# Query and key projections issued in pairs on half the rows each, with another order of pieces, in a two-layer transformer kernel

## The chip, the cores and the metric

The kernel runs on one core of one Trainium2 chip. The metric is the device time of one launch in microseconds (us). PE is TensorE, ACT is ScalarE, DVE is VectorE, POOL is GpSimd, and SP issues most of the DMAs. The profiled execution is one launch, recorded by the hardware profiler.

## The reference

Two transformer layers on x of shape (8, 512, 128), float32. Each layer is attention and then a mixture of experts, both with a layer norm in front and a residual. Layer 0 attention has 16 heads of 8 and works from two latents of 64 values:

```
ct_q  = x @ Wd_q_w  + Wd_q_b           # (.., 64)
query = ct_q @ Wu_q_w + Wu_q_b + rope(ct_q @ Wq_r_w + Wq_r_b)
ct_kv = x @ Wd_kv_w + Wd_kv_b          # (.., 64)
key   = ct_kv @ Wu_k_w + Wu_k_b + rope(x @ Wk_r_w + Wk_r_b)
value = ct_kv @ Wu_v_w + Wu_v_b
attn  = softmax(query @ key.T / 12)    # all positions
out   = (attn @ value) @ Wo_w + Wo_b
```

Its experts are 8 routed (top 2) and 2 shared ones, each silu(x w1) * (x w3) @ w2. Layer 1 attention is causal with ternary weights, 16 query heads and 4 key and value heads; its experts are 6 routed (top 2) and 1 shared.

## The kernel before

The work is cut into sixteen items: 8 batch elements in layer 0, then 8 in layer 1. An item passes four stages, each one slot later than the one before: prepare (norm, projections, query and key layout), rounds (scores, exponentials, values), gather (out projection, norm, router) and experts. So slot n prepares item n, runs the rounds of item n-1, gathers item n-2 and computes the experts of item n-3. Slot 0 has nothing but a prepare; slots 1 to 16 have rounds; slot 17 holds the last gather and the experts of the last two items.

A slot is divided into 32 halves. In an even half PE issues the scores of one round (four matmuls, each on 32 rows of the array, into banks 0 to 3), in an odd half the values of the round before (four matmuls of 32 columns). ACT computes one exponential of 128x1024 in each half; the scores of the next round can only be issued when the exponentials of this round have read the banks. Everything else is a piece with a name, placed by hand in a half: the tables `PLAN` (slots 3 to 7 use entry 0 of prepare, gather and experts, slots 11 to 15 entry 1) and `SPECIAL` (slots 0, 1, 2, 8, 9, 10, 16, 17). Every engine walks the same list in order and does its own part of each piece, so a piece binds the order of an engine, not its time. Scores or values come first in a half, then its pieces.

All pieces share two PSUM banks, `AB` (5) and `BB` (6). `USES` says which of them a piece takes. Before PE writes a bank it waits until the piece before has read it (`free`, counted by `a_read` and `b_read`). An expert piece `x` is six matmuls of float16 on both banks, then for the expert two before it a product with `down` into bank `YB`. DVE copies the bank of the values to `o_sb` after every fourth round (`copy_heads`, L793), and the first values of the next group wait for it.

In a prepare of layer 0, `a_turn` transposes the normed x, ACT makes `xnT`, `a_latent` makes both latents as one tile `ctT`: rows 0 to 63 hold the query latent, rows 64 to 127 the key and value latent. `a_rope_k` projects xnT twice (L1273, L1274). Then come `a_key` (L1277), `a_value` (L1281), `a_rope_q` (L1288, L1289) and `a_query` (L1292). Each is issued over all 128 rows, and the weight tile has 64 rows of zeros:

```
wide = lambda a, low: cat([a, zeros] if low else [zeros, a], 0)
```

DVE adds biases, multiplies by cos and sin (`rope_parts`, L639 and L642, into `ropeA` and `ropeB`), and sums (`rope_sum`, L648 and L651). `a_split_k` and `a_split_q` make float16 high and low parts on ACT (L513) and DVE (L705). SP writes them to DRAM (`k_rows`, `q_rows`) and reads them back as `k_st` and `q_st` (L379, L400), for which the scores of the next slot wait. SP issues everything in one order: keys, then the next x, then queries. In slot 1 DVE also splits the expert weights (`w_split`) and makes the ternary weights (`w_ternary`).

Of the kernel before, what the change touches and what calls it, by code (L numbers as in the profile page):

```python
# [23 lines left out]
ALU = mybir.AluOpType  # L24
# [41 lines left out]
        {4: "w_split", 24: "w_ternary", 29: "w_turn"},),  # L66
# [6 lines left out]
    gather=(  # L73
        {0: "f_out01", 3: "f_out23", 5: "f_turn", 6: "f_project", 7: "f_stats", 10: "f_norm", 13: "f_split",
         24: "f_logits f_scores", 26: "f_choose0 f_choose1", 30: "f_choose2", 31: "f_gates"},
        {1: "f_out01", 2: "f_out23", 4: "f_turn f_rms f_project", 6: "f_stats f_norm", 22: "f_split",
         26: "f_logits f_scores f_choose0 f_choose1", 28: "f_choose2", 31: "f_gates"}),
# [4 lines left out]
SPECIAL = {  # L82
    0: {0: "a_stats a_norm a_turn a_latent a_rope_k a_key a_rope_q a_split_k a_query a_split_q a_value a_norms a_peak "
           "a_flag a_shift"},
    1: {0: "a_stats", 1: "a_norm a_turn", 4: "w_split", 8: "a_latent a_rope_k a_key", 9: "a_split_k a_value",
        12: "a_rope_q", 14: "a_query", 24: "w_ternary", 25: "a_split_q", 27: "a_norms", 29: "w_turn a_peak",
        31: "a_flag a_shift"},
    2: {0: "f_out01 f_out23", 1: "a_stats f_turn", 2: "f_project", 3: "f_stats", 4: "f_norm", 5: "a_norm",
        9: "a_turn a_latent a_rope_k", 11: "a_key", 13: "a_split_k", 14: "a_value", 17: "f_split",
        19: "a_rope_q a_query", 23: "a_split_q f_logits", 24: "f_scores", 25: "a_norms", 27: "a_peak",  # L90
        28: "f_choose0", 30: "a_flag", 31: "a_shift f_choose1 f_choose2 f_gates"},
    BATCH: {0: "x", 2: "f_out01", 3: "a_stats", 4: "f_out23", 5: "a_norm f_turn", 6: "f_project f_stats",
        7: "a_turn a_qkv", 8: "f_norm x", 9: "f_split", 13: "a_square a_rms a_rope", 14: "f_logits", 16: "x",
        17: "f_scores", 19: "f_choose0 f_choose1", 21: "x x x", 22: "a_gain", 23: "x", 25: "f_choose2",
        26: "a_transpose a_split_k", 28: "a_split_q x x", 29: "x", 30: "x_last", 31: "a_shift f_gates"},
    BATCH + 1: {1: "f_out01 f_out23", 3: "a_stats", 4: "a_norm f_turn", 5: "f_project f_stats", 7: "x", 10: "x",
        11: "f_norm", 13: "a_turn a_qkv f_split", 15: "f_logits", 16: "a_square x", 18: "a_rms a_rope",
# [12 lines left out]
    2 * BATCH + 2: {}}  # L110

USES = dict(f_out01="AB", f_out23="AB", f_turn="A", f_project="B", f_split="A", f_logits="B", f_gates="B", x="AB", a_turn="B",
            a_latent="A", a_rope_k="AB", a_key="A", a_value="B", a_rope_q="AB", a_query="A", a_norms="AB", a_peak="A", a_qkv="AB",
            a_transpose="AB", w_turn="A")


# [1322 lines left out]
```

## Time and profile before

| | us |
|---|---|
| median of 3 runs | 1022.67 (1019.36 to 1023.46) |
| the profiled execution | 1019.74 |
| its span | 1017.8 |
| PE busy | 884.5 (87%) |
| DVE busy | 698.1 (69%) |
| ACT busy | 566.7 (56%) |
| mean granted TensorE clock | 0.971 |

The span is from the first to the last instruction; what lies around it is 1.9 us. A granted clock of 1.0 is 2.4 GHz, of 0.5 is 1.2 GHz. Busy PE counts a matmul from its start to its modelled end, so neighbours overlap.

### The profile page before, as it was taken

How to read it: one execution, taken by the hardware profiler on the slowest of the kernel's cores; microseconds unless marked ns; L12 is line 12 of the kernel's file. 1: busy time of each engine (PE TensorE's matmuls, PEld its weight loads, DVE VectorE, ACT ScalarE, POOL GpSimd, SP SyncE). 2: the span in 40 equal slices, each digit the busy share in tenths (PEclk: the TensorE clock that was granted, in tenths of full speed). 3: DMA queues.
4: the chain of work that ended last, by engine and by line, in shares of the span. 5: the costliest groups of instructions: out<-in, count | busy, mean ns of one | idle time of the engine just before them, and what ended most of it. 6: DMA issues, size and time to landing. Idle time of an engine off the chain costs nothing. (4 is left out here: it accounts for less than half of the span.)

```text
span 1017.8 us, 18136 instructions
## 1 busy us (share of the span) xinstructions
PE 884.5 (87%) x6643; PEld 432.7 (43%) x6651; DVE 698.1 (69%) x2088; ACT 566.7 (56%) x833; POOL 159.3 (16%) x132
## 2 busy tenths in 40 slices
PE   7587889999899998998888988888888889899965
PEld 2122234434334353343454544545454545354543
DVE  4765476676665766658657677677878696867576
ACT  1475866566665765657646345365656555454511
POOL 1100001203112031120211201120212111112110
PEclk8699999999999999999999979999999999999999
DMA  6220222221222122212040501204050504031200
GB/s 238 68 62 22 65 102 83 75 65 38 95 63 78 55 67 94 58 38 83 16 162 1 177 2 57 101 8 150 2 157 1 157 1 124 34 87 60 74 1 23
DMA packets 51735, 72.36 MB, mean 71 GB/s; under 512 B 3284, under 2 KB 49148, under 8 KB 49340
## 3 DMA queue, kind: packets, MB, share of 16 engines
q1 hardware_dynamic: 51356, 69.71, 21.3%
q10 hardware_dynamic: 288, 1.45, 0.4%
q8 instruction: 55, 0.90, 0.4%
q14 instruction: 36, 0.29, 0.1%
HBM read 53.90 MB, written 17.26 MB: 70 GB/s over the span
## 5 line engine op out<-in xcount | busy, mean ns | idle before, releaser
L482 ACT ACTIVATE prob<-ps 128x1024 f32<-128x1024 f32 (+3 forms) x512 | 422.0, 863 | 228.1 <-PE ps L1076 114.8
L1091 PE MATMUL ps<-prob,vals 128*32 128x512 f32 (+3 forms) x2048 | 236.7, 534 | 7.8 <-DVE o_sb L793 6.5
L893 DVE SCALAR_TENSOR_TENSOR work<-work,ps 128x512 f32<-128x512 f32 x136 | 93.4, 687 | 99.2 <-ACT work L537 98.4
L1070 PE MATMUL ps<-q_st,k_st 32*128 32x512 f16 (+3 forms) x1024 | 120.6, 349 | 36.8 <-ACT prob L482 29.1
L537 ACT ACTIVATE work<-ps 128x512 f32<-128x512 f32 x136 | 81.3, 597 | 125.2 <-PE ps L1214 123.5
L1235 PEld LDWEIGHTS ps<-down,work 128*128 128x128 f32 x1088 | 141.3, 194 | 19.2 <-issue 3.0
L1235 PE MATMUL ps<-down,work 128*128 128x128 f32 x1088 | 144.5, 278 | 0.9 <-POOL work L450 0.9
L1212 PE MATMUL ps<-f_hi,up_hi 128*128 128x512 f16 x272 | 105.9, 389 | 21.3 <-DVE x_mix L824 10.4
L450 POOL TENSOR_TENSOR work<-work 128x512 f32<-128x512 f32 x56 | 74.0, 1321 | 313.7 <-DVE work L899 296.4
L1070 PEld LDWEIGHTS ps<-q_st,k_st 32*128 32x128 f16 x1024 | 33.9, 91 | 186.9 <-ACT prob L482 124.6
L450 POOL TENSOR_TENSOR work<-work,gate_cols 128x512 f32<-128x512 f32 x50 | 65.4, 1308 | 265.8 <-DVE work L899 265.8
L1213 PE MATMUL ps<-f_lo,up_hi 128*128 128x512 f16 x272 | 104.6, 385 | 0.0
L1214 PE MATMUL ps<-f_hi,up_lo 128*128 128x512 f16 x272 | 104.3, 384 | 0.0
L899 DVE SCALAR_TENSOR_TENSOR work<-work,ps 128x512 f32<-128x512 f32 x136 | 93.6, 688 | 14.8 <-PE ps L1214 2.3
L1091 PEld LDWEIGHTS ps<-prob,vals 128*32 128x32 f32 x2048 | 42.3, 109 | 57.7 <-issue 33.7
L1212 PEld LDWEIGHTS ps<-f_hi,up_hi 128*128 128x128 f16 x272 | 26.5, 97 | 91.8 <-issue 17.7
L793 DVE COPY o_sb<-ps 128x512 f32<-128x512 f32 x64 | 44.0, 688 | 21.1 <-PE ps L1091 20.9
L1076 PE MATMUL ps<-identb,future 128*128 128x128 bf16 x512 | 51.5, 224 | 0.0
L1188 PE MATMUL ps<-first,o_sb 128*128 128x128 f32 x256 | 35.5, 283 | 9.7 <-DVE o_sb L793 4.5
L437 POOL TENSOR_TENSOR x_att<-x_in,second 128x512 f32<-128x512 f32 x8 | 12.4, 1553 | 197.0 <-DVE x_mix L820 107.9
L1214 PEld LDWEIGHTS ps<-f_hi,up_lo 128*128 128x128 f16 x272 | 26.9, 99 | 33.0 <-issue 1.4
L1076 PEld LDWEIGHTS ps<-identb,future 128*128 128x128 bf16 x512 | 29.2, 98 | 19.2 <-issue 13.3
(178 smaller groups left out, 934.5 us busy)
## 6 DMA issues: line engine op xcount, KB each, us to landing
k_st<-k_rows SPq DMA_DIRECT2D x16, 512.0 KB, 4.0
q_st<-q_rows SPq DMA_DIRECT2D x16, 512.0 KB, 3.9
work<-g_rows SPq DMA_DIRECT2D x4, 2048.0 KB, 7.7
gate_cols<-g_rows SPq DMA_DIRECT2D x4, 2048.0 KB, 7.6
work<-g_rows SPq DMA_DIRECT2D x4, 1536.0 KB, 6.6
gate_cols<-g_rows SPq DMA_DIRECT2D x3, 1536.0 KB, 6.6
k_rows<-khi SPq DMA_DIRECT2D x32, 128.0 KB, 2.4
q_rows<-qhi SPq DMA_DIRECT2D x32, 128.0 KB, 3.3
```

The source lines that it names most:

```text
L450: nc.gpsimd.tensor_tensor(v[:, k % 4, :], v[:, k % 4, :], gate_cols[part(i, "experts")][:, e, :], ALU.mult).then_inc(sems["v_gated"], 1)
L482: A(prob[:, j % 3, 2 * half:2 * half + 2, q0:SEQ], ps[:, 2 * half:2 * half + 2, q0:SEQ], ACT.Exp, scale=SCORE_SCALE[layer]).then_inc(sems[ ...
L537: A(th[:, k % 2, :], ps[:, AB, :], ACT.Tanh, scale=0.5 / WS).then_inc(sems["tanh_made"], 1)
L893: V.scalar_tensor_tensor(u[:, k % 2, :], th[:, k % 2, :], 1.0, ps[:, AB, :], ALU.add, ALU.mult).then_inc(a_read, 1)
L899: V.scalar_tensor_tensor(v[:, k % 4, :], u[:, k % 2, :], 0.5 / (WS * WS), ps[:, BB, :], ALU.mult, ALU.mult).then_inc(b_read, 1)
L1070: last = mm(ps[:, hh, q0:SEQ], k_st[head, own, g, kb * P:(kb + 1) * P], q_st[head, own, g, q0:SEQ], start=True, stop=not layer)
L1076: last = mm(ps[:, hh, q0:q0 + P], future[:], identb[:], start=False, stop=True)
L1091: last = mm(ps[32 * hh:32 * hh + 32, OB, q0:SEQ], vh, prob[:, j % 3, hh, q0:SEQ], start=kb == 0, stop=kb == NT - 1)
L1212: mm(ps[:, bank, :], hi, f_hi[n][:], start=True, stop=False)
L1213: mm(ps[:, bank, :], hi, f_lo[n][:], start=False, stop=False)
L1214: mm(ps[:, bank, :], lo, f_hi[n][:], start=False, stop=True).then_inc(full, 1)
L1235: done = mm(ps[:, LAST_BANKS[k] if whole else YB, b * P:(b + 1) * P], v[:, k % 4, b * P:(b + 1) * P], down[:, n * P:(n + 1) * P], start=wh ...
```

## The change

Three things are changed.

The four pieces behind the latents become three, and their matmuls use 64 rows of the array instead of 128. `a_key` now issues the key product on rows 64 to 127 into bank A, and directly behind it the first rope product of the query on rows 0 to 63 into bank B. `a_value` issues the second rope product of the query on rows 0 to 63 into bank B, and then the four value products on rows 64 to 127 into bank A. `a_query` is alone, on rows 0 to 63. `a_rope_q` is gone.

On DVE, `a_key` sums the key and then does the cosine part of the query's rope, `a_value` does the sine part and then the values. The same instructions are issued as before, in another order.

All placements in `PLAN` and `SPECIAL` are new.

```diff
     prepare=(
-        {2: "a_stats", 5: "a_norm", 8: "a_turn", 9: "a_latent", 11: "a_rope_k", 12: "a_key",
-         13: "a_split_k a_value", 15: "a_rope_q a_query", 19: "a_split_q", 21: "a_norms", 24: "a_peak",
-         27: "a_flag", 31: "a_shift"},
-        {1: "a_stats", 5: "a_norm", 7: "a_turn", 8: "a_qkv", 10: "a_square a_rms", 13: "a_rope a_gain",
-         20: "a_transpose a_split_k", 21: "a_split_q", 31: "a_shift"}),
+        {3: "a_stats", 5: "a_norm", 10: "a_turn", 13: "a_latent", 15: "a_rope_k", 16: "a_key", 17: "a_split_k",
+         22: "a_value", 24: "a_query", 25: "a_split_q", 27: "a_norms", 29: "a_peak a_flag", 31: "a_shift"},
+        {1: "a_stats", 6: "a_norm", 8: "a_turn a_qkv", 11: "a_square a_rms", 13: "a_rope", 17: "a_gain",
+         21: "a_transpose a_split_k a_split_q a_shift"}),
     gather=(
-        {0: "f_out01", 3: "f_out23", 5: "f_turn", 6: "f_project", 7: "f_stats", 10: "f_norm", 13: "f_split",
-         24: "f_logits f_scores", 26: "f_choose0 f_choose1", 30: "f_choose2", 31: "f_gates"},
+        {1: "f_out01", 4: "f_out23", 7: "f_turn", 9: "f_project", 10: "f_stats", 13: "f_norm", 18: "f_split",
+         19: "f_logits", 23: "f_scores", 27: "f_choose0", 29: "f_choose1 f_choose2", 31: "f_gates"},
...
     experts=(
-        {0: "x", 6: "x", 17: "x", 18: "x x", 23: "x x", 24: "x", 26: "x", 29: "x", 31: "x_last"},
-        {4: "x", 5: "x", 8: "x", 12: "x", 18: "x", 24: "x", 25: "x", 30: "x_last"}))
+        {2: "x", 10: "x", 15: "x", 17: "x", 19: "x x x x", 20: "x", 25: "x", 29: "x_last"},
+        {6: "x", 8: "x", 9: "x", 11: "x", 17: "x", 22: "x", 25: "x", 30: "x_last"}))
...
-    1: {0: "a_stats", 1: "a_norm a_turn", 4: "w_split", 8: "a_latent a_rope_k a_key", 9: "a_split_k a_value",
-        12: "a_rope_q", 14: "a_query", 24: "w_ternary", 25: "a_split_q", 27: "a_norms", 29: "w_turn a_peak",
-        31: "a_flag a_shift"},
+    1: {0: "a_stats a_norm a_turn a_latent a_rope_k", 2: "a_key", 3: "a_split_k", 4: "a_value", 6: "a_query",
+        8: "a_split_q", 9: "a_norms", 10: "a_peak", 11: "w_split", 12: "a_flag", 23: "a_shift", 24: "w_ternary",
+        26: "w_turn"},
+    2: {1: "f_out01", 5: "f_out23", 7: "f_turn f_project", 10: "f_stats", 13: "a_stats a_norm",
+        17: "a_turn a_latent f_norm", 19: "a_rope_k f_split", 21: "f_logits", 23: "a_key f_scores",
+        25: "a_split_k a_value a_query a_split_q", 26: "a_norms a_peak", 27: "f_choose0", 28: "f_choose1",
+        30: "f_choose2 f_gates", 31: "a_flag a_shift"},
+    BATCH: {0: "f_out01 x x x x x x", 1: "x", 2: "a_stats", 3: "f_out23", 6: "f_turn", 7: "a_norm f_project",
+        8: "f_stats", 9: "a_turn x x", 10: "a_qkv", 11: "a_square a_rms", 12: "x", 14: "a_rope", 16: "x_last",
...
-    2 * BATCH: {0: "f_out01", 2: "f_out23 x", 3: "f_turn", 4: "f_rms", 5: "f_project", 7: "x", 8: "x x x", 10: "x",
-        13: "f_stats", 16: "f_norm x", 17: "f_split", 19: "f_logits f_scores f_choose0", 24: "f_choose1",
-        25: "f_choose2 x_last", 27: "f_gates x+", 30: "x+"},
+    2 * BATCH: {0: "f_out01", 1: "f_out23", 3: "f_turn f_rms", 5: "x", 8: "f_project", 10: "x", 12: "f_stats",
+        15: "f_norm", 17: "x", 19: "f_split", 21: "x", 22: "f_logits", 23: "f_scores f_choose0 x", 24: "x",
+        28: "f_choose1 f_choose2 x", 29: "f_gates", 30: "x_last"},
+    2 * BATCH + 1: {0: "f_out01", 1: "f_out23 f_turn f_rms", 2: "f_project", 3: "x", 4: "x", 5: "x", 6: "x x", 7: "x",
+        8: "f_stats f_norm", 9: "x", 10: "f_split f_logits f_scores f_choose0 f_choose1 f_choose2 x_last",
+        11: "x+", 12: "x+", 13: "x+", 14: "x+ x+ x+", 15: "x+ x_last+"},
...
                                 elif name == "a_key":
+                                    mm(ps[:, home(i, name, AB), :], w_ckv[64:P, 0, :], ctT[64:P, :], start=True, stop=True)\
+                                        .then_inc(a_full, 1)
+                                    mm(ps[:, home(i, name, BB), :], w_q[0:64, 1, :], ctT[0:64, :], start=True, stop=True)\
+                                        .then_inc(b_full, 1)
                                 elif name == "a_value":
+                                    mm(ps[:, home(i, name, BB), :], w_q[0:64, 2, :], ctT[0:64, :], start=True, stop=True)\
+                                        .then_inc(b_full, 1)
+                                    for b in range(NT):
+                                        last = mm(ps[:, home(i, name, AB), b * P:(b + 1) * P], ctT[64:P, b * P:(b + 1) * P],
+                                                  w_ckv[64:P, 1, :], start=True, stop=True)
```

Slot 17 computes the experts of two items: its own as `x`, and as `x+` those of the last item, whose slot 18 is empty. Of the seven `x` pieces of slot 17's item, the tables before had two in slot 16 (`27: x+` and `30: x+`) and five in slot 17, where the list began with `0: "x", 1: "f_out01 x x"`. The new tables have all seven in slot 17, behind `f_project`.

## Rows read from the trace of the kernel before

**Rows 1.** The page, busy time: engine, us, share, instructions.

```profile
PE 884.5 (87%) x6643; PEld 432.7 (43%) x6651; DVE 698.1 (69%) x2088; ACT 566.7 (56%) x833; POOL 159.3 (16%) x132
```

**Rows 2.** Busy time by slot: stretch, length, PE, PEld, DVE, ACT, POOL, clock, DMA.

```profile
0.00:36.29 36.29, 19.29 (x53) 7.89 (x55) 18.43 (x67) 5.29 (x8) 4.26 (x11) 0.77 0.62 214
36.29:83.43 47.14, 39.39 (x227) 9.78 (x229) 30.72 (x80) 33.84 (x38) 3.39 (x1) 0.89 0.16 45
83.43:132.57 49.14, 39.36 (x271) 13.04 (x269) 26.23 (x88) 35.24 (x42) 1.27 (x1) 1.00 0.15 44
132.57:197.33 64.76, 60.61 (x408) 27.23 (x409) 43.04 (x120) 41.10 (x52) 11.88 (x9) 1.00 0.20 67
...
456.28:520.75 64.47, 55.76 (x402) 26.50 (x399) 42.36 (x127) 40.77 (x55) 10.77 (x9) 1.00 0.22 70
520.75:582.38 61.63, 54.96 (x463) 30.34 (x463) 43.30 (x127) 31.26 (x55) 10.77 (x9) 0.97 0.31 108
582.38:647.06 64.68, 57.60 (x466) 32.10 (x463) 44.91 (x136) 31.01 (x55) 10.76 (x9) 0.92 0.19 60
647.06:700.46 53.40, 47.39 (x424) 26.12 (x420) 41.18 (x129) 29.51 (x52) 8.70 (x7) 0.97 0.16 48
700.46:752.21 51.75, 45.72 (x421) 25.33 (x421) 41.09 (x129) 29.56 (x53) 8.70 (x7) 1.00 0.25 78
...
912.22:959.82 47.60, 45.40 (x414) 23.93 (x414) 30.30 (x95) 27.39 (x46) 7.63 (x6) 1.00 0.19 57
959.82:1017.78 57.96, 36.39 (x229) 24.69 (x228) 41.05 (x125) 8.58 (x15) 7.58 (x6) 0.93 0.08 29
```

**Rows 3.** Timeline of PE in slot 3: start, length, line, form, count, [idle before].

```profile
153.34 1.13 PE L1277 MATMUL ps<-ctT,first 128*128 128x512 f32 x2 [0.28 <-DVE ropeA L639]
154.40 1.07 PE L1091 MATMUL ps<-prob,vals 128*32 128x512 f32 x8
155.39 1.16 PE L1281 MATMUL ps<-first,ctT 128*128 128x128 f32 x8
156.39 0.60 PE L1111 MATMUL ps<-first,f_xn 128*128 128x128 f32 x4
...
158.77 1.12 PE L1288 MATMUL ps<-ctT,second 128*128 128x512 f32 x2 [0.46 <-DVE f_lo L832]
159.73 1.02 PE L1289 MATMUL ps<-ctT,second 128*128 128x512 f32 x2
160.74 1.12 PE L1292 MATMUL ps<-ctT,second 128*128 128x512 f32 x2
161.80 0.40 PE L1070 MATMUL ps<-q_st,k_st 32*128 32x512 f16 x4
```

**Rows 4.** Timeline of PE in slot 3, waits at its two ends.

```profile
137.31 0.39 PE L1070 MATMUL ps<-q_st,k_st 32*128 32x512 f16 x2 [0.64 <-ACT prob L482]
...
194.04 0.38 PE L1220 MATMUL ps<-first,gate 128*32 128x128 f32 x2 [0.96 <-DVE gate L880]
```

**Rows 5.** Groups of instructions in slot 3: count | busy us, mean ns | idle before.

```profile
L482 ACT ACTIVATE prob<-ps 128x1024 f32<-128x1024 f32 x32 | 31.5, 1024 | 13.4 <-PE ps L1070 13.4
```

**Rows 6.** SP's queue in slot 3, and the page's median landing of `q_st`.

```profile
171.10 1.17 SPq L393 DMA_DIRECT2D q_rows<-qhi  x2
174.65 0.36 SPq L400 DMA_DIRECT2D q_st<-q_rows  x1
...
q_st<-q_rows SPq DMA_DIRECT2D x16, 512.0 KB, 3.9
```

**Rows 7.** Timeline of PE in slot 10, at the lower clock.

```profile
586.08 1.93 PE L1188 MATMUL ps<-first,o_sb 128*128 128x128 f32 x8 [1.51 <-DVE y_tok L800]
```

**Rows 8.** Timeline of PE in slot 1: values behind the copy of the heads.

```profile
74.15 1.89 PE L1091 MATMUL ps<-prob,vals 128*32 128x512 f32 x5 [1.87 <-DVE o_sb L793]
```

**Rows 9.** Timeline of DVE in slot 17: first expert of the last item, last additions.

```profile
991.48 0.68 DVE L893 SCALAR_TENSOR_TENSOR work<-work,ps 128x512 f32<-128x512 f32 x1
...
1007.27 7.27 DVE L914 SCALAR_TENSOR_TENSOR x_mix<-ps,gate,x_mix 128x128 f32<-128x128 f32 x24
```

More of the change, by code:

```diff
@@ L78 @@
+        {0: "f_out01", 1: "f_out23", 4: "f_turn", 5: "f_rms f_project", 8: "f_stats f_norm", 23: "f_split",
+         27: "f_logits f_scores f_choose0", 28: "f_choose1", 29: "f_choose2", 31: "f_gates"}),
     experts=(
-        {0: "x", 6: "x", 17: "x", 18: "x x", 23: "x x", 24: "x", 26: "x", 29: "x", 31: "x_last"},
-        {4: "x", 5: "x", 8: "x", 12: "x", 18: "x", 24: "x", 25: "x", 30: "x_last"}))
+        {2: "x", 10: "x", 15: "x", 17: "x", 19: "x x x x", 20: "x", 25: "x", 29: "x_last"},
+        {6: "x", 8: "x", 9: "x", 11: "x", 17: "x", 22: "x", 25: "x", 30: "x_last"}))
@@ L82 @@
 SPECIAL = {
-    0: {0: "a_stats a_norm a_turn a_latent a_rope_k a_key a_rope_q a_split_k a_query a_split_q a_value a_norms a_peak "
+    0: {0: "a_stats a_norm a_turn a_latent a_rope_k a_key a_value a_split_k a_query a_split_q a_norms a_peak "
            "a_flag a_shift"},
-    1: {0: "a_stats", 1: "a_norm a_turn", 4: "w_split", 8: "a_latent a_rope_k a_key", 9: "a_split_k a_value",
-        12: "a_rope_q", 14: "a_query", 24: "w_ternary", 25: "a_split_q", 27: "a_norms", 29: "w_turn a_peak",
-        31: "a_flag a_shift"},
@@ L88 @@
[L88 to L95, printed above, removed]
@@ new lines @@
+    BATCH + 1: {0: "f_out01 x x", 2: "a_stats", 3: "f_out23", 4: "a_norm", 5: "f_turn", 7: "f_project",
+        9: "a_turn f_stats", 10: "a_qkv f_norm", 16: "a_square a_rms a_rope x", 18: "f_split",
+        20: "a_gain x x x x", 22: "a_transpose a_split_k a_split_q", 23: "a_shift x", 24: "f_logits",
+        25: "f_scores x", 26: "x", 27: "f_choose0 f_choose1", 28: "x_last", 31: "f_choose2 f_gates"},
+    BATCH + 2: {1: "f_out01 f_out23", 3: "f_turn", 6: "a_stats f_rms", 8: "a_norm x", 10: "f_project f_stats",
+        11: "a_turn a_qkv a_square x", 12: "a_rms", 14: "x", 15: "x", 16: "a_rope x", 19: "a_gain", 20: "f_norm",
+        21: "a_transpose a_split_k a_split_q", 23: "f_split", 24: "a_shift x x x x x",
+        26: "f_logits f_scores f_choose0", 27: "x_last", 28: "f_choose1", 31: "f_choose2 f_gates"},
@@ L110 @@
     2 * BATCH + 2: {}}
 USES = dict(f_out01="AB", f_out23="AB", f_turn="A", f_project="B", f_split="A", f_logits="B", f_gates="B", x="AB", a_turn="B",
-            a_latent="A", a_rope_k="AB", a_key="A", a_value="B", a_rope_q="AB", a_query="A", a_norms="AB", a_peak="A", a_qkv="AB",
+            a_latent="A", a_rope_k="AB", a_key="AB", a_value="AB", a_query="A", a_norms="AB", a_peak="A", a_qkv="AB",
             a_transpose="AB", w_turn="A")
@@ L125 @@
 LAST_BANKS = (YB, 0, 1, 2, 3, OB, AB)
-SPARE = dict(a_key={AB: 0}, a_value={BB: 1}, a_rope_q={AB: 2, BB: 3}, a_query={AB: OB})
+SPARE = dict(a_key={AB: 0, BB: 1}, a_value={AB: 2, BB: 3}, a_query={AB: OB})
 HEAD_C, F_C, A_C, O_C = (0, 80), (80, 84), (84, 88), (88, 92)
@@ L1275, in _ @@
                                 elif name == "a_key":
-                                    free(i, name)
-                                    mm(ps[:, home(i, name, AB), :], w_ckv[:, 0, :], ctT[:], start=True, stop=True).then_inc(a_full, 1)
-                                elif name == "a_value":
-                                    free(i, name)
-                                    for b in range(NT):
-                                        last = mm(ps[:, home(i, name, BB), b * P:(b + 1) * P], tile(ctT, b), w_ckv[:, 1, :],
-                                                  start=True, stop=True)
-                                    last.then_inc(b_full, 1)
-                                elif name == "a_rope_q":
                                     if numbers[i] == 0:
```

51 lines of the change are left out of this document (20 added, 31 removed).

## The prediction

> **What bounds the kernel now.** I read the page first, then the busy time of each slot, then PE's timeline in one slot, and last the places where PE or ACT waits. On the page PE is the busiest engine, far ahead of DVE and ACT [rows 1]. That average hides four regimes [rows 2]. Slots 3 to 7 last 64.76 us each (one row stands for five alike), and PE is busy for 60.61 of them: PE sets their length, and only 4.15 us of idle time can be won by placing pieces better. Slots 1 and 2 have few expert pieces; they last 47.14 and 49.14 us with PE idle for 7.7 and 9.8, and it is ACT's exponentials and chains of small DVE steps that PE waits for. Slots 8 to 10 last 64.47, 61.63 and 64.68 us with 6.7 to 8.7 us of idle PE, and slots 11 to 15 have 51.75 us (slot 12) with 6.0 idle and DVE busy for 41.09. Slot 17 (57.96 us) is a chain: PE is busy for 36.39 only.
>
> **Part 1, the pairs.** Before, in slot 3, the key product takes 1.06 us (from 153.34 to 154.40), the four value products 1.00 (155.39 to 156.39), the two rope products of the query 1.97 (158.77 to 160.74), the query product 1.06 (160.74 to 161.80) [rows 3]. Together 5.09. A float32 product is two passes (x2 in the rows) and all 128 rows of the array are streamed, half of them against zeros. After: pair one costs what one product costs, 1.06, if its halves run side by side; pair two the same, since the 1.00 of the values hides behind the second rope product; the query stays at 1.06. Sum 3.18, so 1.9 us less PE time in each slot. The trace has no float32 pair on 64 rows. The nearest row is that of the values of a round: four float32 products of 32 columns, eight passes in all, are out of the way 0.99 us after they start (154.40 to 155.39) [rows 3], so the passes of different products do run at once where they sit in different parts of the array; the four scores on 32 rows each span 0.40 together [rows 3]. I take full overlap. The bounds are this 1.9 us and nothing at all.
>
> TensorE: Matmul & The Clock Gate (the Trainium skill, section on packing small matmuls) says the opposite for the order of starts: matmuls begin and end strictly in program order. By that rule the second pass of the first product goes ahead of the first pass of the second, a pair is three passes long, and the slot wins about half as much; the eight passes of the values row would need five passes of time, and they take two.
>
> A change between the ways the array is divided costs little here: the key product, which is followed by values, takes 1.06 us, the first rope product, which is followed by its like, 0.96 (158.77 to 159.73) [rows 3], so 0.10 each. The three new pieces have scores, values or experts on both sides, as three of the old ones had, so at most three more changes, 0.3 us a slot; I book 0. TensorEngine Tiling (the Trainium skill, key properties) says that such a change drains the engine; the 0.10 agrees, and by it the sum would stay within those 0.3.
>
> Where does the 1.9 count? In slots 3 to 7, where PE is the bound: 5 x 1.9 = 9.5 us. In slots 1 and 2 I book it in part 4. On DVE and ACT nothing is saved: the same instructions run.
>
> **Part 2, the order in slots 3 to 7.** ACT needs 31.5 us for 32 exponentials, 2.0 a round [rows 5]; a round in which PE has less work than this makes PE wait. Scores and values are about 1.4 of it [rows 3]. Before, PE waited at both ends of the slot: 0.64 us for an exponential in the second round of scores, because `x` and its tanh had been put ahead of it, and 0.96 for the gates at the end [rows 4]. The new order has no `x` in the first two halves, so the first wait shrinks, and so do the waits for the output banks there; I book 1.7 won. Against that it gathers four `x` in half 19 and leaves thin rounds: round 0 (scores and `f_out01`, about 1.4), round 3 (`f_turn`, with a copy on ACT), round 6 (`a_latent`, again a copy on ACT) and round 13 (norms). Each falls 0.1 to 0.6 short of what ACT needs, together about 0.7 lost. The choice of experts still ends just before the gates, so that wait stays. Net 1.0 less idle, 4.15 to about 3.1: 5 x 1.0 = 5. The bounds: no idle time removed or 2 us more of it a slot (slot 2 shows 9.8 where rounds are thin), or 2.5 removed.
>
> The query is split at half 25, not 19. From the first write of `qhi` to the read of `q_st` is 3.55 us (171.10 to 174.65), and 3.9 to land [rows 6], 7.5 in all. Behind half 25 PE still has four values, three scores, `a_norms`, `x_last` and the gates, over 10 us. So SP's queue (the next x and the keys are well ahead) hides it. Without that cover each slot would start up to 2 us late.
>
> **Part 3, slots 8 to 17.** Slot 10 runs 8% short of full clock [rows 2]; half clock for twice that share is 10.3 us at 1.2 GHz, and eight output transposes take 1.93 us there [rows 7]. It follows an opening where PE waits for DVE again and again. The new list opens slot 10 in a similar way but with a shorter wait chain; most of the 5.1 us should come back, I book 5. Slot 8 now puts seven `x` at the front and its splits at half 20; its 8.7 us of idle PE should fall by 2. Slot 9 has its `x` at the two ends and a DVE chain of norms between them; I book 1.5 of its 6.7. Slots 11 to 15: the same work with `f_out01` and `f_turn` earlier, and the splits in the same place; the idle 6.0 is made of DVE chains (the bank of `f_project` is free only when the norm is done), which stay. I book 0, between 1 us lost and 1 won a slot. Slot 11 lasts 53.40 at clock 0.97 where slot 12 lasts 51.75 at 1.00 [rows 2]: a short stretch at half clock costs 1.65.
>
> The end gets longer. What an `x` costs PE follows from slots 2 and 3: 60.61 less 39.36 busy, for ten of them and the small rest of the same stages, 2.1 us each [rows 2]. Slot 16 loses two `x`, but it was filled by them (45.40 busy of 47.60) [rows 2], and its next thin rounds wait for ACT and for `f_project`'s norm: +1. In slot 17 seven `x` instead of five stand ahead of the last item's experts, whose first DVE step came 31.66 us after the slot's start (959.82 to 991.48) [rows 2, 9]. From there all is fixed, with 7.27 us of additions at the end [rows 9]. Two more `x` ahead of it cost 2 x 2.1 = 4.2, and the output chain, now in front, meets fewer of them: +4.
>
> **Part 4, slots 0 to 2.** In slot 0 DVE does the values ahead of the key's low part, and SP sends the queries after the keys, so `q_st` is later by one DVE step of this size, 0.7 (L893: 0.68) [rows 9]. In slot 1 `w_split` moves from half 4 to 11. DVE is then held by it and by `w_ternary` until near the end, with copies of the heads queued behind both; PE waited 1.87 us for such a copy already [rows 8]. The projections, put in front, are faster. These cancel. Slot 2 splits keys and queries at the same half 25, which strings their DMAs one behind the other; that ends about when the slot ends. I book +1 for the three.
>
> **The sum.** -9.5 -5 -8.5 +5 +1 = -17. Against the profiled execution (1019.74: span 1017.8 and 1.9 around it) this is 1002.7. The median of the runs shown is 2.9 higher, which gives 1005.7. I forecast 1004, between the two.
>
> **The rivals.**
> - Half an overlap: a pair is three passes long, 1.4 to 1.5 us. That saves 1.0 a slot instead of 1.9 and gives 1009. For it speaks that a product's two passes are issued together; against it, the row of the values. 0.12.
> - No overlap: the pairs do not do what they are for. The order alone is left: 1004 + 9.5 = 1013, up to 1019 with more array changes. 0.06.
> - The order removes more idle time than I book: 2.5 a slot in slots 3 to 7 and 1 in slots 11 to 15: 1004 - 7.5 - 5 = 991. That pieces are moved apart in nearly every slot speaks for it; the four `x` in one half speak against. 0.14.
> - Slower: the clock. Thin rounds and waits at a slot's opening let the clock fall to half, as in slots 10 and 11. Each short stretch costs 1.65 us, one like slot 10's 5.1. If it came in all thirteen slots from 3 to 15, 13 x 1.65 = 21 would take back the gain (1025); with three long ones among them it is 1035. It decides from about ten short or four long ones. For it: round 0 to 3 are thinner than before. Against: the mean clock was 1.00 in slots 2, 3 and 8 in spite of their waits [rows 2]. 0.10.
> - Late DMAs: keys and queries of slot 2, or queries of slots 3 to 7, land after the slot's end; 1 to 2 us in six slots, 1012. 0.06.
>
> The forecast itself has 0.52, with a range of its own from 996 to 1011. The measurement tells 0.5%, some 5 us, from no change, so faster is below 1017.6. Faster: 0.51 of the forecast, the half overlap (0.11), the larger gain (0.14) and 0.05 of no overlap and late DMAs: 0.81. Same: the other 0.07 of those two, 0.02 of forecast and half overlap, 0.01 of the clock: 0.10. Slower: the clock in all other forms: 0.09. The range must reach from near the larger gain to the edge of no overlap: 989 to 1019.
>
> **What would show it.** L1277's successors in slot 3: the two products of `a_key` start within 0.05 us of each other and the next matmul comes 1.1 us after them (a half overlap shows 1.5, none 2.0). Slots 3 to 7 last about 61.8 us, PE idle for about 3.1. Slot 10 is below 60 us with clock near 1.0. Slot 17 lasts about 62 us. The prediction is wrong if slots 3 to 7 stay above 63.5 us, if the clock is at half in many slots, or if scores at a slot's start wait for the DMA of `q_st`.

## The result: a little faster, less than half of the forecast

The changed kernel takes 1012.26 us (median of 17 runs, 1008.49 to 1017.54) against 1019.36 us (17 runs, 1015.38 to 1023.46) of the kernel before on the same chip: a ratio of 0.9934, with a 95% interval from 0.9914 to 0.9954. It is 7.1 us faster. The forecast was 17 us less in the sum, and 1004. The profiled execution has a span of 1007.8 against 1017.8, and it is this 10.0 that can be divided among the slots.

The busy line of the page of the changed kernel, beside [rows 1]:

```profile
PE 867.0 (86%) x6643; PEld 422.8 (42%) x6651; DVE 689.8 (68%) x2066; ACT 569.1 (56%) x833; POOL 156.3 (16%) x132
```

PE is busy 17.5 us less, but the span fell by 10.0 only: the difference is new idle time. VectorE has 22 instructions fewer, most of them in slots 8 and 10, where the new tables let two groups of its small `rs` steps run as one. So "the same instructions run" holds for the pieces of the pairs, but not for the whole. The busy time by slot of the changed kernel, in the columns of [rows 2] (length, PE, PEld, DVE, ACT, POOL, clock, DMA share, GB/s):

```profile
0.00:33.57 33.57, 15.91 (x53) 6.28 (x55) 18.94 (x69) 5.29 (x8) 4.26 (x11) 0.82 0.67 231
33.57:85.15 51.58, 41.53 (x226) 10.47 (x228) 29.20 (x78) 34.23 (x38) 1.26 (x1) 0.78 0.15 41
85.15:135.47 50.32, 38.90 (x271) 12.50 (x269) 26.32 (x88) 35.23 (x42) 1.28 (x1) 0.93 0.14 43
135.47:199.14 63.67, 58.82 (x411) 26.55 (x409) 42.30 (x120) 41.45 (x52) 11.43 (x9) 1.00 0.20 67
453.81:519.01 65.20, 56.80 (x402) 26.53 (x399) 41.71 (x117) 40.95 (x55) 11.22 (x9) 1.00 0.21 70
519.01:577.57 58.56, 52.39 (x462) 29.70 (x463) 41.53 (x126) 30.98 (x55) 10.77 (x9) 1.00 0.24 78
577.57:638.65 61.08, 52.99 (x464) 29.72 (x464) 43.75 (x124) 31.28 (x56) 11.31 (x9) 1.00 0.23 74
638.65:691.86 53.21, 46.34 (x421) 25.22 (x420) 40.89 (x129) 29.55 (x53) 8.76 (x7) 1.00 0.25 76
...
945.23:1007.79 62.56, 40.43 (x240) 25.87 (x240) 43.41 (x128) 9.77 (x17) 7.62 (x6) 0.89 0.11 36
```

Slots 12 to 16 are left out of this fence, and one row stands for slots 3 to 7. Beside [rows 2], each group of slots against its term in the sum:

| slots | forecast | measured | lengths |
|---|---|---|---|
| 0 to 2 | +1 | +2.9 | end at 135.47, before at 132.57 |
| 3 to 7 | -14.5 | -5.4 | 5 x (63.67 - 64.75) |
| 8 to 10 | -8.5 | -5.9 | 184.84, before 190.78 |
| 11 to 15 | 0 | -3.1 | 262.06, before 265.16 |
| 16 and 17 | +5 | +1.5 | 107.08, before 105.56 |

Slots 3 to 7 are the miss. PE is busy there for 58.82 us instead of 60.61, 1.8 less, close to the 1.9 of the forecast. But idle time, which the new order was to lower from 4.15 to 3.1, rose to 4.85.

The pairs do run side by side. PE's timeline of the changed kernel in slot 4 (start, length, engine, line), first the key pair, then the starts of the value pair:

```profile
224.91 0.67 PE L1277 MATMUL ps<-ctT,first 64*128 64x512 f32 x1 [0.21 <-DVE work L896]
224.92 0.69 PE L1279 MATMUL ps<-ctT,second 64*128 64x512 f32 x1
225.42 0.59 PE L1277 MATMUL ps<-ctT,first 64*128 64x512 f32 x1
225.45 0.59 PE L1279 MATMUL ps<-ctT,second 64*128 64x512 f32 x1
225.97 1.06 PE L1089 MATMUL ps<-prob,vals 128*32 128x512 f32 x8
...
246.24 0.69 PE L1283 MATMUL ps<-ctT,second 64*128 64x512 f32 x1
246.25 0.71 PE L1286 MATMUL ps<-first,ctT 64*128 64x128 f32 x4
...
247.33 1.07 PE L1089 MATMUL ps<-prob,vals 128*32 128x512 f32 x8
```

The two first passes start 0.01 us apart, the two second passes 0.03, and the next matmul comes 1.06 us after the start (1.09 at the value pair): two products in the time of one. The starts do not go product by product. TensorE: Matmul & The Clock Gate (the Trainium skill, section on packing small matmuls) has matmuls begin and end strictly in program order. Were that so for each pass, the pair would be three passes long, some 1.5 us; it takes 1.06, and the measurement decides.

The idle time stands in the chain of waits of PE, slot 3 of the changed kernel (line, what it waited for, us in total, times, longest):

```profile
PE ps L1197 <- DVE f_lo L829: 0.8, 1, 0.8
PE ps L1210 <- DVE ropeA L639: 0.6, 1, 0.6
PE ps L1109 <- DVE x_mix L817: 0.5, 1, 0.5
...
PE ps L1218 <- DVE gate L877: 0.4, 1, 0.4
PE ps L1068 <- ACT prob L481: 0.4, 2, 0.2
```

Against [rows 4] the longest wait for exponentials did shrink (0.64 to 0.2), and so did that for the gates (0.96 to 0.4). In their place stand the router's logits, which wait 0.8 for the low half of the features, and an expert step behind the key pair, which waits 0.6 for its bank: `ropeA L639` is VectorE's drain of the pair's second bank.

### The profile page after: what moved, and what is told of

It reads as the page before. It is cut to its first block and busy times, and to the rows that moved or that the text cites. A ratio compares the mean times of both kernels' runs of the same rounds, so it can differ in the third digit from the quotient of the medians.

```text
span 1007.8 us, 18138 instructions
## 1 busy us (share of the span) xinstructions
PE 867.0 (86%) x6643; PEld 422.8 (42%) x6651; DVE 689.8 (68%) x2066; ACT 569.1 (56%) x833; POOL 156.3 (16%) x132
## 5 line engine op out<-in xcount | busy, mean ns | idle before, releaser
L1068 PE MATMUL ps<-q_st,k_st 32*128 32x512 f16 (+3 forms) x1024 | 118.2, 350 | 25.6 <-ACT prob L481 15.8
L436 POOL TENSOR_TENSOR x_att<-x_in,second 128x512 f32<-128x512 f32 x8 | 10.3, 1286 | 222.7 <-DVE x_mix L817 124.5
L1186 PEld LDWEIGHTS ps<-first,o_sb 128*128 128x128 f32 x256 | 27.4, 140 | 22.6 <-issue 13.6
```

The lines of the kernel that those rows point to most:

```text
L1068: last = mm(ps[:, hh, q0:SEQ], k_st[head, own, g, kb * P:(kb + 1) * P], q_st[head, own, g, q0:SEQ], start=True, stop=not layer)
L1186: last = nc.tensor.transpose(ps[:, AB + b % 2, g * P:(g + 1) * P], o_sb[:, g, b * P:(b + 1) * P], ident[:])
```

## The experiments

My theory after the result was that the pairs are worth their 1.9 us of PE time and that the new order gives part of it away in waits of its own. The rival was that PE does not set the slot where the pairs stand, so that they give little in any order. All lengths below are of slots 3 to 7, which are alike in a kernel unless the text says otherwise; the changed kernel has 63.67, the kernel before 64.75.

**Pairs without the new order, order without pairs.** The first takes the tables of before, with the dropped piece `a_rope_q` taken out of them:

```
-    15: "a_rope_k", 16: "a_key", 17: "a_split_k", 22: "a_value", 24: "a_query", ...
+    11: "a_rope_k", 12: "a_key", 13: "a_split_k a_value", 15: "a_query", ...     (and all SPECIAL tables)
```

> The changed code (pairs on 64 rows, rope of the query joined with the key and value pieces) with the order of pieces of the kernel before, the separate rope piece dropped from it. Theory A, the pairs are worth their PE time and the new order costs idle time: slots 3 to 7 about 63.0 us each (64.75 less 1.9 of weight and matmul time, plus up to 0.2 for the longer key and value pieces), so 8 to 9 us over five slots against before, slots 8 to 17 as before within 1 us each; total about 1010 to 1012. Rival B, another engine's chain sets the slot and the pairs give little: slots 3 to 7 at 64.3 or more, total 1018 or more. Rival C, the joined pieces stall without the new order (the values wait for the key's drain): slots 3 to 7 above 65.

Measured: 1034.59 us, ratio 1.0161 (1.0138 to 1.0184), slower than the kernel before. The slots 3 to 7 take 68.38, 66.66, 70.65, 67.98 and 67.97. Two of them by busy time, then PE's timeline in slot 4:

```profile
198.26:264.92 66.66, 59.09 (x412) 26.68 (x409) 43.30 (x120) 41.22 (x52) 11.90 (x9) 1.00 0.22 71
264.92:335.57 70.65, 63.17 (x412) 27.39 (x408) 43.30 (x120) 41.43 (x52) 11.89 (x9) 0.93 0.20 64
```

```profile
219.88 0.66 PE L1278 MATMUL ps<-ctT,first 64*128 64x512 f32 x1 [1.16 <-DVE ropeB L640]
...
223.49 0.66 PE L1284 MATMUL ps<-ctT,second 64*128 64x512 f32 x1 [1.48 <-DVE ropeA L640]
...
226.25 0.63 PE L1110 MATMUL ps<-first,f_xn 128*128 128x128 f32 x4 [1.59 <-DVE vals L655]
```

Rival C held. PE needs 1.5 us less in slot 4 (59.09 of 60.61), but now waits 4.2 us in three places, each time for VectorE's drain of a bank (the drain is the instruction that reads the bank, after which PE may write it again): each pair needs both banks free and fills both, so PE waits ahead of each pair and behind the second. The slot is 1.9 us longer even at full clock. In the other four slots, which have the same tables, the granted clock is below 1.00 (0.93 to 0.98). That makes another 8.3 us over the five: they sum to 341.6, and five of the slot at full clock would be 333.3. Two slots of this run also serve as a check for later, as it has the old tables there: slot 10 takes 62.6 us and slot 15 takes 51.7, both at clock 1.00.

The second takes every product over all 128 rows again, all else as changed:

```
-    mm(ps[:, home(i, name, AB), :], w_ckv[64:P, 0, :], ctT[64:P, :], start=True, stop=True)
+    mm(ps[:, home(i, name, AB), :], w_ckv[:, 0, :], ctT[:], start=True, stop=True)     (and the other four alike)
```

> The changed kernel with every product of the latents taken over all 128 rows again; order, banks and joined pieces stay as changed. Theory A: slots 3 to 7 rise from 63.67 by the 1.9 us of PE time, to 65.4 to 65.6, 9 us in all, total about 1021 to 1022. Rival B (PE does not set the slot): 63.7 to 64.0, total within 2 us of the changed kernel.

Measured: 1016.59 us, 0.9994 (0.9974 to 1.0014), no different from before. A slot by busy time:

```profile
200.36:264.68 64.32, 60.40 (x413) 27.30 (x410) 42.25 (x120) 41.45 (x52) 11.44 (x9) 1.00 0.23 71
```

Neither theory's number: 64.32 lies between 64.0 and 65.4. PE is busy for 1.6 us more than in the changed kernel, and the slot is 0.65 longer: of what the pairs save on PE, 0.9 becomes idle time. The new order, with the joined pieces, gives 0.43 (64.75 to 64.32): 0.2 is less PE time, likely since products of the same form now follow each other, and 0.2 less idle time. So my theory had the order as the culprit, and it is the pairs' own gain that is lost.

The times of whole kernels tell such things only coarsely. Four of the runs below have slots 3 to 7 within 0.1 us of the changed kernel's and all other slots as in it (key pair on 128 rows; both banks drained first; that with the split at half 20, and at 19). Their ratios are 0.9945 to 0.9964, and the changed kernel's is 0.9934: some 2 us apart for kernels that should be alike. Against their mean the run without pairs is 3.8 us slower, which agrees with 5 x 0.65 = 3.3.

**The key pair alone.** Where is it lost? This run puts back only the two products of the key pair to 128 rows.

> The changed kernel with the key pair alone (key and first rope half of the query) taken over all 128 rows, value and query as changed. Theory I, PE's gain of some 1.0 us at the key pair is given back in the 0.64 us wait for the drained bank behind it: slots 3 to 7 at 63.8 to 64.1. Rival J, each pair's gain is kept in full: slots 3 to 7 at 64.6 or more. With no pair at all they took 64.32.

Measured: 1012.83 us, 0.9964 (0.9941 to 0.9987), and the slots at 63.73. Without the key pair the values of the round start 1.88 us after the key product (229.29 to 231.17), with it 1.06. So the pair saves PE 0.8 us, and the slot gets 0.06 of it, less than either theory had. The timeline of VectorE and PE behind the key's products, slot 4, first of this run, then of the changed kernel:

```profile
229.29 1.10 PE L1277 MATMUL ps<-ctT,first 128*128 128x512 f32 x2 [0.21 <-DVE work L896]
...
230.42 0.75 DVE L645 SCALAR_TENSOR_TENSOR ropeA<-ps,first,ropeA 128x512 f32<-128x512 f32 x1 [1.28 <-PE ps L1277]
...
231.17 1.07 PE L1089 MATMUL ps<-prob,vals 128*32 128x512 f32 x8
...
237.24 0.18 PE L1197 MATMUL ps<-gw_hi,f_hi 128*128 128x8 f16 x1 [0.80 <-DVE f_lo L829]
```

```profile
226.05 0.75 DVE L645 SCALAR_TENSOR_TENSOR ropeA<-ps,first,ropeA 128x512 f32<-128x512 f32 x1 [1.28 <-PE ps L1277]
...
227.56 0.75 DVE L639 SCALAR_TENSOR_TENSOR ropeA<-ps,first,second 128x512 f32<-128x512 f32 x1
228.35 0.69 DVE L790 COPY o_sb<-ps 128x512 f32<-128x512 f32 x1
228.37 0.39 PE L1210 MATMUL ps<-f_hi,up_hi 128*128 128x512 f16 x1 [0.58 <-DVE ropeA L639]
...
232.79 0.18 PE L1197 MATMUL ps<-gw_hi,f_hi 128*128 128x8 f16 x1 [0.79 <-DVE f_lo L829]
```

VectorE's first drain starts 1.13 us after the key product (229.29 to 230.42), and with the pair 1.14 (224.91 to 226.05): a pair does not make its first bank ready sooner, it only adds the second. From there VectorE's steps are the same in both: key bank, key sum, second bank (L645, L648, L639), one behind the other, and the second bank is free 3.4 us after the key product started. Without the pair PE arrives there just behind the drain (the expert's next matmuls start at 232.83, the drain ended at 232.68). With the pair it arrives 0.8 us earlier, and waits 0.58 (228.37). The logits come 7.95 us after the key product without the pair and 7.88 with it.

The value pair keeps more. Between the run without pairs and this one, which has the value pair alone, the slot falls from 64.32 to 63.73, 0.59 us, of 0.86 that the pair saves PE (1.95 us from its first matmul to the values in the run without pairs, 1.09 with it). The rest goes the same way. VectorE and PE of the changed kernel behind the value pair:

```profile
248.19 0.69 DVE L654 TENSOR_TENSOR vals<-ps,second 128x512 f32<-128x512 f32 x1
...
248.93 1.12 PE L1291 MATMUL ps<-ctT,second 64*128 64x512 f32 x2
```

The query product starts 0.05 us after VectorE has drained the values' bank (248.88), and 0.60 after the start of the scores ahead of it (248.33); without pairs it follows them after 0.32 (250.48 to 250.80).

**Moving what waits.** Two runs move a piece of the steady slots away from a wait: the logits one half later, and the expert step `x` from behind the key pair to behind the split.

```
-    18: "f_split", 19: "f_logits"
+    18: "f_split", 20: "f_logits"
...
-    15: "x", 17: "x", 19: "x x x x"
+    15: "x", 19: "x x x x x"
```

> The changed kernel with one piece moved: the router's logits in slots 3 to 7 one half later (19 to 20), so that PE has one more half of work before it asks for the split features. Theory A, PE's 0.86 us wait there is idle time added by the order and nothing else ends later: slots 3 to 7 about 62.9 each, total 4 us less, about 1008. Rival D, the wait only moves on (the scores behind the logits, or the next bank): slots 3 to 7 within 0.3 of 63.67, total within 1.5 us of the changed kernel.

> The changed kernel with one expert step x of slots 3 to 7 moved from half 17 (behind the key pair) to half 19 (behind the split), so that PE doesn't ask for the key pair's second bank at once. Theory I, VectorE's drains of the two banks set when PE can go on, and the pair's time is lost there: the 0.64 us wait goes, slots 3 to 7 at 63.0 to 63.2, total 2.5 to 3 us less. Rival D, a wait only moves on to the next request for a bank: slots 3 to 7 within 0.3 of 63.67.

Measured: 64.02 a slot (1013.4 us, 0.9955, 0.9938 to 0.9973) and 64.15 (1016.46 us, 0.9995, 0.9975 to 1.0015). PE's timeline, first of the later logits, then of the moved `x`:

```profile
234.34 0.39 PE L1210 MATMUL ps<-f_hi,up_hi 128*128 128x512 f16 x1 [0.79 <-DVE f_lo L829]
```

```profile
230.74 1.06 PE L1089 MATMUL ps<-prob,vals 128*32 128x512 f32 x8 [1.23 <-DVE o_sb L790]
```

The second of them also has slots 5 and 7 at 65.64 and 65.60 us with a granted clock of 0.97; the 64.15 is that of the three at full clock.

In both the wait comes back in another place. The expert step needs the same bank as the logits, and waits for the same `f_lo`. And without the `x`, the values of the round wait 1.23 us for the copy of the heads, which stands in VectorE's queue behind the three steps of the key pair. Rival D was right in kind: no wait was won. But it had the slots within 0.3 us, and they are 0.35 and 0.48 longer than the changed kernel's.

**Draining both banks first.** The query's rope half gets a buffer of its own, so that VectorE can drain the second bank ahead of the key's sum.

```
+    ropeC = sb("ropeC", [P, SEQ])
-    rope_sum(i, name, 1, kf, "key_made")
-    rope_part(i, name, ropeA, 5, cosT, BB)
+    rope_sum(i, name, 1, kf, "key_made", ropeA, lambda: rope_part(i, name, ropeC, 5, cosT, BB))
```

> The changed kernel with a rope buffer of its own for the query: VectorE drains both banks of the key pair back to back and adds up the key only then, so the second bank comes free 0.69 us earlier; no work is added or left out. Theory I, the drains give back the key pair's gain: the 0.64 us wait of the expert step behind the pair goes and slots 3 to 7 take 63.0 to 63.2, total 2.5 to 3 us less than the changed kernel. Rival K, the chain through the split and ScalarE's exponentials takes it up, as it did when the step x was moved: slots 3 to 7 within 0.3 of 63.67.

Measured: 1013.11 us, 0.9961 (0.9945 to 0.9977), slots at 63.78. The expert step no longer waits, but the transposes of the features do. ScalarE, VectorE and PE behind the pair:

```profile
230.14 0.63 ACT L513 ACTIVATE khi<-kf 128x512 f16<-128x512 f32 x1 [1.47 <-DVE kf L651]
...
231.34 0.58 ACT L537 ACTIVATE work<-ps 128x512 f32<-128x512 f32 x1
231.94 0.69 DVE L893 SCALAR_TENSOR_TENSOR work<-work,ps 128x512 f32<-128x512 f32 x1 [0.45 <-ACT work L537]
232.78 0.63 PE L1112 MATMUL ps<-first,f_xn 128*128 128x128 f32 x4 [1.20 <-DVE work L893]
```

The key's sum is now later, so its two splits on ScalarE are later, and the expert step's own tanh (L537) is queued behind them; its matmuls had ended at 230.37. Perfetto Trace Analysis (the Trainium skill, per-engine timelines) says that ScalarE and VectorE take their instructions strictly in order, and these rows agree.

**The key's split out of the way.** `a_split_k` (0.63 + 0.63 us of ScalarE, 0.68 of VectorE) goes from half 17 to 20 or 19, with both banks drained first, or alone:

```
-    17: "a_split_k"
+    20: "a_split_k"     (or 19)
```

> Both banks of the key pair drained back to back, as in the run before it, and the split of the key (two operations of ScalarE, one of VectorE, 0.63 + 0.63 + 0.68 us) moved in slots 3 to 7 from half 17 to half 20, so that neither queue has it between the key pair and the router's logits. Theory L, the in-order queues of VectorE and ScalarE behind the key pair set this stretch: the 1.27 us wait of the features' transposes goes down to 0.6 or less and slots 3 to 7 take 62.9 to 63.3. Rival M, the stretch is set by exponentials and scores between halves: slots 3 to 7 within 0.3 of 63.78.

> The changed kernel with the split of the key alone moved from half 17 to half 20 in slots 3 to 7. The second bank of the pair is still drained behind the key's sum. Theory L: the 0.64 us wait of the expert step stays, since the split is queued behind that drain, and the wait of the logits (0.85) changes little: slots 3 to 7 at 63.4 to 63.8. Rival: 63.0 or less, then the split alone was in the way.

> As e12, but the split of the key at half 19, ahead of four expert steps between which ScalarE stood idle for 1.6 to 1.7 us each, instead of half 20. In e12 the stretch from the key pair to the logits was 0.75 us shorter than in the changed kernel (7.13 against 7.88), and 0.88 us was given back at the half in which the split now stood ahead of an expert step and the exponentials on ScalarE. Theory L, the queues decide and there is room in half 19: slots 3 to 7 at 62.9 to 63.2, total 2.5 to 3.5 us less than the changed kernel. Rival M, whatever is gained early in the slot is given back later for another reason: 63.6 to 63.8.

Measured: 63.77 (1011.71 us, 0.9945, 0.9921 to 0.9968), 64.52 (1016.76 us, 1.0003, 0.9977 to 1.0029) and 63.59 (1013.71 us, 0.9959, 0.9938 to 0.9979). In the first and the third the stretch from key pair to logits is 7.13 us (226.79 to 233.92 in the third), 0.75 shorter, as theory L had it. Then it is lost. The two places, first of half 20 (ScalarE and PE), then of half 19 (from the key pair on):

```profile
247.57 0.62 ACT L513 ACTIVATE khi<-kf 128x512 f16<-128x512 f32 x1
...
248.76 0.58 ACT L537 ACTIVATE work<-ps 128x512 f32<-128x512 f32 x1
...
249.77 0.92 PE L1071 MATMUL ps<-q_st,k_st 32*128 32x512 f16 x4
250.98 0.66 PE L1286 MATMUL ps<-ctT,second 64*128 64x512 f32 x1 [0.29 <-DVE work L899]
```

```profile
226.79 0.66 PE L1280 MATMUL ps<-ctT,first 64*128 64x512 f32 x1 [0.21 <-DVE work L899]
...
233.92 0.18 PE L1200 MATMUL ps<-gw_hi,f_hi 128*128 128x8 f16 x1 [0.77 <-DVE f_lo L832]
...
234.60 0.69 DVE L705 TENSOR_TENSOR klo<-kf,khi 128x512 f16<-128x512 f32 x1 [0.74 <-ACT khi L513]
...
235.68 0.39 PE L1213 MATMUL ps<-f_hi,up_hi 128*128 128x512 f16 x1 [0.63 <-DVE r L842]
```

Wherever it stands, the split is queued ahead of a step by which a bank comes free: in half 20 ahead of an expert's tanh and the exponentials of the round (the scores at 249.77 take 0.92 us where they take 0.39 in the changed kernel, and the value pair waits 0.29), in half 19 on VectorE ahead of the read of the logits, for which the next expert step waits 0.63. Alone, without the early drain, it wins nothing and costs the same 0.85. Theory L was right about the stretch and wrong about the slot; the result is rival M's. I take from this that a saving on one engine is handed on to the queues of the two others, and that no single move among the six kernels tried keeps more than 0.1 us of it. That no order at all would keep it is not shown.

**The first and the last slots.** Three runs take tables of single slots back to their old form.

> The changed kernel with the order of slot 1 alone taken back (the separate rope piece dropped). Theory A, the new order of slot 1 costs the 4.45 us by which that slot grew: slot 1 at 46 to 48, total 3 to 4.5 us less than the changed kernel, about 1008. Rival E, slot 1's growth is the other side of slot 0's gain (a phase of PE's granted clock that moves between the two): slot 0 and 1 together stay within 1 us of 85.15.

> The changed kernel with the order of slots 1 and 2 taken back (the separate rope piece dropped). With slot 1 alone taken back, slots 0 to 2 took 136.6 us; with the whole old order 129.9. Theory G, slot 2's new order is what costs, since it asks for the latents late and its own work waits: slots 0 to 2 end at 130 to 131.5, total 4 to 6 us less than the changed kernel. Rival H, the 129.9 was the clock's phase alone: slots 0 to 2 end at 134 to 136.

> The changed kernel with the order of slots 16 and 17 alone taken back. Theory A: the two slots take 105.6 us as in the kernel before, against 107.1 with the new order, so the total falls by 1 to 2 us against the changed kernel. Rival F: their length hangs on the clock's phase and not on their order, then the sum stays within 0.7 us of 107.1, or moves with a half clock stretch that shows in the granted clock.

Measured. Slot 1 alone: 1007.25 us, 0.9900 (0.9877 to 0.9923), its slots 0 to 2 ending at 136.60 where the changed kernel has 135.47. Slots 0 and 1 together take 85.34, against 85.15, as rival E had it. But this one trace misleads, for the point at which the clock rises moves between executions: in the eight profiled kernels with the pairs and the new slot 1 the two slots end between 83.31 and 88.86 (mean 86.0), in the seven with the old one between 80.95 and 85.34 (mean 82.5). By these means the order of slot 1 costs some 3.5 us. The ratio is 3.5 us below the changed kernel's and 5.8 below the mean of the four runs that should be alike, so theory A was nearer. Slots 1 and 2: 1006.71 us, 0.9904 (0.9874 to 0.9934), and slots 0 to 2 end at 128.59. By busy time, slot 2 of this run:

```profile
81.41:128.59 47.18, 37.44 (x271) 12.43 (x269) 26.22 (x88) 35.26 (x42) 1.27 (x1) 1.00 0.15 45
```

In the trace this is theory G, by more than it asked. Six profiled kernels with the pairs and the old order of slots 1 and 2 end slot 2 between 128.15 and 131.05 (mean 129.6), the eight with both new ones between 134.39 and 139.97 (mean 137.0). Of these 7.4 us some 3.9 are left for slot 2. The lengths of slot 2 say the same (50.3 to 51.3 with the new order, 47.2 to 48.3 with pairs and the old), but the ratio with both slots old (0.9904) is not below that with slot 1 old (0.9900), so the share of slot 2 rests on the profiled executions. What is seen there, in PE's timeline of the changed kernel:

```profile
119.20 0.67 PE L1283 MATMUL ps<-ctT,second 64*128 64x512 f32 x1 [1.12 <-DVE ropeA L639]
...
121.87 1.12 PE L1291 MATMUL ps<-ctT,second 64*128 64x512 f32 x2 [1.50 <-DVE vals L654]
125.89 0.61 PE L1119 MATMUL ps<-qsq,blockones 128*128 128x512 bf16 x1 [2.57 <-ACT qsq L516]
127.56 0.58 PE L1124 MATMUL ps<-first,norms 128*1 128x128 f32 x2 [1.07 <-DVE norms L712]
127.77 2.08 PE L1089 MATMUL ps<-prob,vals 128*32 128x512 f32 x8
```

`a_value a_query a_split_q` stand in one half and `a_norms a_peak` in the next; each waits for a step of VectorE or ScalarE on the one before, 6.3 us in four waits. With the old table the same pieces are spread over halves 11 to 27, and the wait at the norms is 0.51. But the old table has other waits, so that PE's idle time in the slot differs by 1.7 us only (11.4 and 9.7). The rest is PE's busy time at a lower clock: in the changed kernel it is 0.50 from 124.2 to 131.0, behind the first two of these waits, and the values at 127.77 take 2.08 us instead of 1.07. All profiled kernels with the new slot 2 have a granted clock of 0.90 to 0.97 in it, those with the old one 0.97 or 1.00. How much either does alone is not shown.

The last slots: 1011.51 us, 0.9948 (0.9921 to 0.9974), 106.17 against 107.08; 0.9 less where 1.5 was expected, too little to tell on the whole kernel.

**The best of both.** Order of slots 1, 2, 8, 16 and 17 as before, all else as changed; then the same with both banks drained first, and that with the split at half 20 or 19.

> The changed kernel with the order of slots 1, 2, 8, 16 and 17 taken back, pairs and the order of slots 3 to 7 and 9 to 15 as changed. If slots add up: the 1000.4 of slots 1 and 2 taken back, less 0.8 at slot 8 (65.3 to 64.5) and 0.9 at slots 16 and 17, so a span of about 998.7 and a median about 1000 to 1004. Rival: the slots don't add up, since each hands its buffers and its clock on to the next; then it isn't below the 1006.7 of slots 1 and 2 alone by more than 1 us.

> The same with both banks of the key pair drained back to back. Theory I: another 2.5 to 3 us less over slots 3 to 7, median about 998 to 1001. Rival K: the same as without within 1.5 us.

> Order of slots 1, 2, 8, 16 and 17 taken back, both banks drained back to back and the key's split at half 20 in slots 3 to 7. By theory L another 2.5 to 4 us under the 1003.2 of the same without the split moved: 999 to 1001. By the rival M about 1003.

> The order of slots 1, 2, 8, 16 and 17 taken back with both banks drained back to back and the key's split at half 19. By theory L about 3 us less than the 1003.2 without the split moved: 999 to 1001. By rival M about 1003.

| kernel | us | ratio to before (95%) |
|---|---|---|
| old slots 1, 2, 8, 16, 17 | 1003.88 | 0.9865 (0.9842 to 0.9888) |
| and banks drained first | 1003.19 | 0.9858 (0.9835 to 0.9881) |
| and split at half 20 | 1003.83 | 0.9875 (0.9836 to 0.9913) |
| and split at half 19 | 1002.61 | 0.9854 (0.9825 to 0.9884) |

The four can't be told apart, and all lie below the changed kernel (0.9934). Against the mean of the four runs that should be like the changed kernel (0.9957) they gain 9.6 us; slots 1 and 2 by their means (7.4), slot 8 (0.8) and slots 16 and 17 (1.1) make 9.3. The slots nearly add up: in the first, slot 8 takes 64.46, slots 16 and 17 106.02 and slots 3 to 7 63.7 again. The drain and the split give nothing, as in the runs above.

## Why the prediction was off

**Part 1, the pairs on PE: right.** Both products start together, the next matmul comes 1.06 us later, and PE is busy 1.8 us less a slot (forecast 1.9). The pairs themselves give 1.6 of it, as the run without them shows; the other 0.2 comes with the order. The half overlap, given 0.12, and no overlap, given 0.06, are out. The cheap change of the array's division (0.10 each, booked at 0) shows no cost in the rows.

**"Where does the 1.9 count? In slots 3 to 7, where PE is the bound": this step failed.** The step took PE's busy share for the whole slot, and made every us of PE a us of the slot: 5 x 1.9 = 9.5. Measured with and without pairs in the same order it is 5 x 0.65 = 3.3. The reason is one that the prediction had named only to set aside ("On DVE and ACT nothing is saved: the same instructions run"). A pair fills two banks at once; its first bank is ready no sooner, and VectorE needs the same run of steps before PE can go on. The key pair gives 0.06 of its 0.8 us for that, the value pair 0.59 of its 0.86. Idle of 4.15 us in 64.76 did not mean that PE set the pace at the place of the change. The bound "nothing at all" was kept for the overlap, and none for a wait.

**Part 2, the order: direction right, size off.** "Net 1.0 less idle" was 0.43 of slot length, of which 0.2 is idle time (5 x 0.43 = 2.2 instead of 5). The waits at both ends shrank as told; the logits' wait behind the split (0.8) and that of the transposes of `a_turn` for VectorE, some 13 us into the slot (0.5), were not foreseen. The two steps together are the -14.5 that measured -5.4. My mark for "wrong", slots above 63.5, was met at 63.67. Apart from the first of all, at the start of slot 1, the scores never waited for `q_st`.

**Part 3.** Slot 10 gave 3.6 of the 5 booked and stayed at 61.08, above the 60 named, though the clock did come back to 1.00 from 0.92; its idle PE rose from 7.1 to 8.1. Part of the 3.6 is luck: in the run with the pairs in the old order the old table of slot 10 has clock 1.00 too and takes 62.6, so the order gives 1.5 us and the clock of that execution 2.1. Slot 9 gave 3.1 (booked 1.5). Slot 8 got 0.7 longer instead of 2 shorter: seven `x` at its front lowered PE's idle time from 8.7 to 8.4 only, while its busy time rose by 1.0. Slots 11 to 15 gave 3.1 for a forecast of 0, and 2.6 of it is slot 15 (54.29 at clock 0.97, now 51.71 at 1.00), which takes 51.7 at clock 1.00 with the old table too: this is clock, not order. The five slots sum to between 261.4 and 264.6 in the profiled kernels with the new order, so one trace does not fix them to a microsecond. And the price of a short stretch at half clock was misread: slot 11, held against slot 12 for it, still takes 53.21 now that its clock is 1.00. Slot 17 came out at 62.56 for a forecast of about 62; slot 16 lost two `x` and 3.1 us where I had +1: its thin rounds did not stall, and the work I thought was filler was its length.

**Part 4.** +1 was +2.9 in the profiled pair, and by the runs with old tables the new order of slots 1 and 2 costs 7.4 us in the means of the profiled spans (3.5 in slot 1, which I had let cancel, and 3.9 in slot 2), and 3 to 5 by the ratio of the run that changes these two slots alone, taken against the changed kernel or against the four runs that should be like it. The late chain in slot 2 had been seen for its DMAs and not for its banks, nor for the clock that falls behind it.

**The sum.** Slots 3 to 7 missed by 9.1 us. The other four terms missed by +1.9, +2.6, -3.1 and -3.5, which nearly cancel; that the total came out no further off is luck.

**The rivals.** None of the five is what happened. "Slower: the clock" did not come in slots 3 to 15 of the profiled changed kernel but did with the old one and the pairs: 8.3 us over five slots. The range of 989 to 1019 held the time.

## What to carry to other kernels

Before you book a saving on the busiest engine, ask what its next instruction waits for at that place: two products issued as one fill two banks at once, and both are drained by an engine that has not become faster. Moving the next user of these banks further away was tried here and won nothing, as the next piece then waited for the same engine. Compare orders over several profiled executions where the clock still changes, since one trace can give the wrong answer by several us. And price each moved piece in the in-order queues of the other engines, where it then stands ahead of something.

## What had not been expected of the hardware

- Passes of two float32 products on 64 rows each interleave: starts at 224.91, 224.92, 225.42 and 225.45, two products in 1.06 us.
- Waits of 4.2 us in three places of a slot that is otherwise busy came with a granted clock of 0.93 to 0.98 in four of five slots, where 4.85 us of idle time in the changed kernel goes with 1.00 in all five. With `x` moved behind the split, a wait of 1.2 us in place of one of 0.6 came with 0.97 in two of five. The same tables gave 1.00 in the other slots, so the waits alone do not decide it.
